# Softmax attention over a masked score matrix: the leaky step as the larger of two exponentials, three of eight units transposed by DMA

## The edit

Units 0, 1 and 2 of a tile are now turned by the DMA (two before), so TensorE transposes five. For units 0 and 1 the leaky step falls away: ScalarE takes the exponential of the plain score (`flat`, SBUF) and that of the score with the steeper slope (PSUM), and VectorE takes the larger of the two. GpSimd does the three remaining leaky pieces whole, and the normalising step of a finished tile moves from VectorE to GpSimd. VectorE's low part stands ahead of its masked maximum and of the new operation in a step. The high part of unit 2 follows right behind its exponential on ScalarE. The turned units are mixed after the others, the third one in the first step of the tile that follows. `turn` has one buffer in place of two.

```diff
@@ -41,7 +41,8 @@
 FLAG_SCORE = 1e15
 FLAG_PART = 32768.0
 UNITS = 8
-TURNED = 2
+TURNED = 3
+PEAKED = 2
...
-        turn = sb("turn", [P, 2, 2 * TURNED * BANK], f16)
+        turn = sb("turn", [P, 2 * TURNED * BANK], f16)
+        flat = sb("flat", [P, PEAKED * BANK], f32)
...
+        def due(j, r, lag, lag_0=None):
+
+            t = 2 * UNITS * j + r
+            if lag_0 is not None and t == lag_0:
+                return 0
+            i, u = divmod(t - lag, UNITS)
+            return i if u == 0 and 0 <= i < TILES and (lag_0 is None or i > 0) else None
+
+        def turn_free(eng, i):
+
+            if not first(i):
+                eng.wait_ge(turned_in[(i - 1) % 2], 16 * ((i - 1) // 2 + 1))
 
...
-        LAST_LEAKY_LAG = 11
         T_LAG = 13
+        PEAK_EXP_LAG = EXP_LAG + 1
+        LARGER_LAG = PEAK_EXP_LAG + 1
...
-                sp.dma_start_transpose(turned[:, s, :, :], turn[:, s, :]).then_inc(turned_in[s], 16)
+                sp.dma_start_transpose(turned[:, s, :, :], turn[:, :]).then_inc(turned_in[s], 16)
...
             def leaky(i, s, c):
-                width = HALF if c < QUARTERS - 1 else BANK
-                part = probs[:, s, HALF * c:HALF * c + width]
-                pool.wait_ge(relu_ready, QUARTERS * i + c + 1)
-                nc.gpsimd.tensor_tensor(part, part, relu[:, c % 2, 0:width], ALU.add).then_inc(leaky_ready, 1)
+                part = probs[:, s, HALF * c:HALF * c + HALF]
+                pool.wait_ge(relu_ready, QUARTERS * HEAD + (QUARTERS - 1) * (i - HEAD) + c)
+                nc.gpsimd.tensor_tensor(part, part, relu[:, c % 2, :], ALU.add).then_inc(leaky_ready, 1)
 
+            def normalise(i, s):
+                pool.wait_ge(rstd_ready, i + 1)
+                if not first(i, 2):
+                    pool.wait_ge(stored[s], 8 * (i - s))
+                settled(pool)
+                nc.gpsimd.tensor_scalar(normed[:, s, :], y[:, s, :], neg_mean[:, s:s + 1], rstd[:, s:s + 1],
+                                        ALU.add, ALU.mult).then_inc(norm_ready, 1)
...
-                    n = g - (UNITS - 3 if is_last(i) else UNITS - 2)
-                    if 0 <= n < TURNED:
-                        mix_turned(i, off % 2, n)
+                    if g >= UNITS - 2:
+                        mix_turned(i, off % 2, g - UNITS + 2)
+                off, g = back_0(j, r, MIX_LAG + UNITS)
+                i = 2 * j + off
+                if g == 0 and exists(i):
+                    mix_turned(i, off % 2, TURNED - 1)
...
-                if u % 2 or first(i, HEAD) or not exists(i):
+                if u % 2 or u == 0 or first(i, HEAD) or not exists(i):
...
+            def exp_flat(i, s):
+
+                act.wait_ge(shift_ready, i + 1)
+                if not first(i, HEAD + 1):
+                    act.wait_ge(larger_ready, PEAKED * (i - HEAD))
+                nc.scalar.activation(flat[:, :], probs[:, s, 0:PEAKED * BANK], ACT.Exp, bias=shift[:, s:s + 1],
+                                     scale=1.0 / SCORE_SCALE).then_inc(flat_ready, 1)
+
             def do_turn_exp(j, r):
 
-                off, g = back_t(j, r, TURN_EXP_LAG)
-                i = 2 * j + off
-                if g >= TURNED or not exists(i):
-                    return
-                s = off % 2
-                wait_leaky(i, 0)
+                for g in range(TURNED):
+                    lag = PEAK_EXP_LAG if g < PEAKED else TURN_EXP_LAG
+                    i = due(j, r, lag + g, TURN_EXP_LAG - 2 + g)
+                    if i is not None and (g < PEAKED or first(i)):
+                        exp_unit(i, i % 2, g)
+
+            def exp_unit(i, s, g):
                 wait_bank(act, i, g)
-                nc.scalar.activation(trans_ps[:, bank(i, g), :], probs[:, s, g * BANK:g * BANK + BANK], ACT.Exp,
-                                     bias=shift[:, s:s + 1], scale=1.0 / SCORE_SCALE).then_inc(turn_exp_ready, 1)
+                part = probs[:, s, g * BANK:g * BANK + BANK]
+                if g < PEAKED and not first(i, HEAD):
+
+                    act.wait_ge(steep_ready, i - HEAD + 1)
+                    bias, scale = steep[:, s:s + 1], (1.0 + KINK) / SCORE_SCALE
+                else:
+                    wait_leaky(i, g * BANK // HALF)
+                    bias, scale = shift[:, s:s + 1], 1.0 / SCORE_SCALE
+                nc.scalar.activation(trans_ps[:, bank(i, g), :], part, ACT.Exp, bias=bias,
+                                     scale=scale).then_inc(turn_exp_ready, 1)
 
             def do_high(j, r):
-                off, g = back_t(j, r, HI_LAG)
-                i = 2 * j + off
-                if not exists(i):
-                    return
-                s = off % 2
+                off, g = back_0(j, r, HI_LAG)
+                i = 2 * j + off
+                if not exists(i) or (g == TURNED - 1 and not first(i)):
+                    return
+                high(i, g)
+                if g == TURNED - 2 and not first(i):
+                    exp_unit(i, off % 2, TURNED - 1)
+                    high(i, TURNED - 1)
+
+            def high(i, g):
+                s = i % 2
                 if g < TURNED:
-                    act.wait_ge(turn_exp_ready, TURNED * i + g + 1)
-                    if not first(i, 2):
-                        act.wait_ge(turned_in[s], 8 * (i - s))
-                    out = turn[:, s, g * BANK:g * BANK + BANK]
+                    if g < PEAKED and not first(i, HEAD):
+                        act.wait_ge(larger_ready, PEAKED * (i - HEAD) + g + 1)
+                    else:
+                        act.wait_ge(turn_exp_ready, TURNED * i + g + 1)
+                    turn_free(act, i)
+                    out = turn[:, g * BANK:g * BANK + BANK]
                 else:
                     act.wait_ge(transposed, UNITS_T * i + g - TURNED + 1)
                     wait_probT(act, i, g)
...
                     do_head_relu(j, r)
+                    do_high(j, r)
                     do_turn_exp(j, r)
-                    do_high(j, r)
                     do_relu(j, r)
                     do_exp(j, r)
...
-            def do_last_leaky(j, r):
-                off, u = back(r, LAST_LEAKY_LAG)
-                i = 2 * j + off
-                if u or first(i, HEAD) or not exists(i):
-                    return
-                dve.wait_ge(relu_ready, QUARTERS * i + QUARTERS)
-                part = probs[:, off % 2, N - BANK:N]
-                nc.vector.tensor_tensor(part, part, relu[:, 1, BANK:HALF], ALU.add).then_inc(last_leaky_ready, 1)
+            def do_larger(j, r, g):
+
+                i = due(j, r, LARGER_LAG + g)
+                if i is None or first(i, HEAD):
+                    return
+                dve.wait_ge(flat_ready, i - HEAD + 1)
+                dve.wait_ge(turn_exp_ready, TURNED * i + g + 1)
+                out = trans_ps[:, bank(i, g), :]
+                nc.vector.tensor_tensor(out, out, flat[:, g * BANK:g * BANK + BANK], ALU.max).then_inc(larger_ready, 1)
...
+                elif step == 2:
+                    dve.wait_ge(shift_ready, i + 1)
+                    nc.vector.tensor_scalar(steep[:, s:s + 1], shift[:, s:s + 1], kink_bias[:, :], None,
+                                            ALU.subtract).then_inc(steep_ready, 1)
...
-                off, u = back_0(j, r, MIX_LAG + (8, 8, 8, 10, 10, 11)[step])
+                off, u = back_0(j, r, MIX_LAG + (10, 10, 10, 12, 12, 13)[step])
...
+                    nc.vector.tensor_scalar(neg_mean[:, s:s + 1], mean_var[:, s, 0:1], -1.0, None,
+                                            ALU.mult).then_inc(eps_added, 1)
...
                     do_tail(j, r, 0)
                     do_head_masked(j, r)
+                    do_tail(j, r, 5)
                     do_low(j, r)
+                    do_larger(j, r, 0)
                     do_tail(j, r, 1)
                     do_tail(j, r, 2)
                     do_tail(j, r, 3)
-                    do_norm(j, r)
                     do_masked(j, r)
-                    do_tail(j, r, 5)
                     do_max(j, r, 1)
                     do_tail(j, r, 4)
-                    do_last_leaky(j, r)
+                    do_max(j, r, 2)
+                    do_larger(j, r, 1)
                     if isinstance(j, int) and j == 0 and r in (4, 6):
                         split_xT(r // 2)
                     if isinstance(j, int) and j == 0 and r == 8:

```

More of the change, by code:

```diff
@@ L102, in graph_attention @@
         shift = sb("shift", [P, 2], f32)
+        steep = sb("steep", [P, 2], f32)
+        neg_mean = sb("neg_mean", [P, 2], f32)
         part_sum = sb("part_sum", [P, 1], f32)
@@ L155, in graph_attention @@
         leaky_ready = sem("leaky_ready")
-        last_leaky_ready = sem("last_leaky_ready")
         max_part_ready = sem("max_part_ready")
@@ L161, in graph_attention @@
         turn_exp_ready = sem("turn_exp_ready")
+        steep_ready = sem("steep_ready")
+        flat_ready = sem("flat_ready")
+        larger_ready = sem("larger_ready")
```

(90 more changed lines are left out.)

## What the kernel has to compute

```python
# x: 4096 x 128 f32, adj: 4096 x 4096 int32 (0 or 1), W: 4 x 128, b: 4
hw = x[None] * W[:, None]
e = leaky_relu(einsum("knd,md->knm", hw, x) + b[:, None, None], 0.2)
alpha = where(adj == 1, e[0], -9e15)   # 2, 3 and 4 would choose e[1] to e[3]
out = layernorm(x + softmax(alpha, axis=-1) @ x)
```

## Where the time went without the edit

| what | value |
|---|---|
| time, median of 3 runs | 460.67 us (460.22 to 461.25) |
| the profiled execution's own time | 462.25 us |
| span of its trace | 460.5 us |
| busy in the window from 200 to 256 us (56 us): PE, DVE, ACT, POOL | 56.00, 55.59, 52.87, 56.00 us |
| POOL L399, 1,024 columns (leaky), mean of one in that window | 2363 ns |
| POOL L399, 512 columns | 1265 ns |
| POOL L392 (mask), mean of one | 1165 ns |
| ACT: L700 (ReLU, 1,024 columns), L733 (exponential, 1,024), L745 (exponential of a turned unit, 512), L763 (high part, 512) | 1145, 1149, 684, 592 ns |
| turn to turned, DMA transposes | 32 |

### One profiled run, no edit

The page is one execution under the profiler, slowest core; times in us unless marked ns, Lnnn a source line. Parts: engine busy times, 40 slices in busy tenths (PEclk is TensorE's granted clock), DMA queues, the critical chain, the costliest instruction groups (busy, mean ns, idle before and its releaser), DMA issues.

```text
span 460.5 us, 11325 instructions
## 1 busy us (share of the span) xinstructions
PE 438.6 (95%) x3648; PEld 329.7 (72%) x3649; DVE 439.5 (95%) x891; ACT 417.3 (91%) x559; POOL 418.0 (91%) x294
## 2 busy tenths in 40 slices
PE   7769899999999999999999999999999999999884
PEld 6337677777777777777777777777777777777673
DVE  4989999999999999999999999999999999999983
ACT  4899899999899999999999999999999999999981
POOL 1659999999999999999999999999999999999820
PEclk9999999999999999999999999999999999999999
DMA  7993758656647765666677665657775676772220
GB/s 220 355 346 70 219 209 219 226 198 184 181 168 234 236 218 198 174 170 201 216 235 236 199 197 175 174 199 231 236 224 200 185 179 178 211 236 51 53 54 21
DMA packets 81527, 88.80 MB, mean 193 GB/s; under 512 B 68416, under 2 KB 76608, under 8 KB 77632
## 3 DMA queue, kind: packets, MB, share of 16 engines
q1 hardware_dynamic: 80800, 88.09, 62.7%
q10 hardware_dynamic: 672, 0.00, 0.1%
HBM read 69.21 MB, written 2.10 MB: 155 GB/s over the span
## 4 chain that ended last, share of the span: by engine, by line
PE 81%; DVE 6%; issue 6%; DMA 2%; ACT 2%; POOL 1%; SPq 1%; DVEq 0%; POOLq 0%; ACTq 0%
PE work_ps L551 22%; PE work_ps L534 16%; PE score_ps L488 11%; PE work_ps L553 11%; PE score_ps L497 11%; PE score_ps L489 11%; DVE probs L923 2%; DMA adj<-in_adj 2%; DVE probT_lo L872 1%; ACT probs L733 1%; DVE probs L890 1%; DVE turn L872 0%; POOL mask L392 0%; DVE normed L1005 0%; ACT probT_hi L763 0%
## 5 line engine op out<-in xcount | busy, mean ns | idle before, releaser
L399 POOL TENSOR_TENSOR probs<-probs,relu 128x1024 f32<-128x1024 f32 x124 | 260.1, 2098 | 9.3 <-ACT relu L700 9.3
L392 POOL TENSOR_SCALAR mask<-adj 128x1024 bf16<-128x1024 int32 x128 | 148.6, 1161 | 13.2 <-DMA adj<-in_adj 13.2
L551 PE MATMUL work_ps<-xparts,probT_hi 128*128 128x257 f16 x768 | 149.6, 274 | 3.7 <-DVE probT_lo L872 3.7
L700 ACT ACTIVATE relu<-probs,relu_bias 128x1024 f32<-128x1024 f32 x124 | 142.0, 1145 | 0.5 <-DVE chunk_max L923 0.5
L553 PE MATMUL work_ps<-xparts,probT_lo 128*128 128x129 f16 x768 | 139.4, 218 | 0.0
L763 ACT ACTIVATE probT_hi<-work_ps 128x512 f16<-128x512 f32 x192 | 113.8, 594 | 23.1 <-PE work_ps L534 20.7
L872 DVE SCALAR_TENSOR_TENSOR probT_lo<-work_ps,probT_hi 128x512 f16<-128x512 f32 x192 | 131.0, 682 | 2.1 <-ACT probT_hi L763 1.5
L534 PEld LDWEIGHTS work_ps<-ident,probs 128*128 128x128 f32 x768 | 95.0, 141 | 35.6 <-ACT probs L733 0.4
L923 DVE CUSTOM_DVE_ANT_0 probs<-score_ps,mask,chunk_max 128x1024 f32<-128x1024 f32 x93 | 118.2, 1271 | 0.0
L534 PE MATMUL work_ps<-ident,probs 128*128 128x128 f32 x768 | 114.9, 273 | 0.1
L733 ACT ACTIVATE probs<-probs,shift 128x1024 f32<-128x1024 f32 x96 | 110.2, 1148 | 0.0
(11 more groups left out here) (75 smaller groups left out, 374.8 us busy)
## 6 DMA issues: line engine op xcount, KB each, us to landing
adj<-in_adj SPq DMA_DIRECT2D x30, 2048.0 KB, 7.8
adj<-in_adj SPq DMA_DIRECT2D x8, 512.0 KB, 9.6
x<-in_x SPq DMA_DIRECT2D x4, 512.0 KB, 8.9
out<-normed SPq DMA_DIRECT2D x32, 64.0 KB, 5.6
turned<-turn SPq DMA_TRANSPOSE x32, 5.5
w_col<-in_L_gnn_W ACTq DMA_DIRECT2D x1, 2.0 KB, 4.6
b_all<-in_L_gnn_b ACTq DMA_DIRECT2D x1, 2.0 KB, 8.1
```

The costliest lines, as they stand in the source:

```text
L392: nc.gpsimd.tensor_scalar(mask[:, s, cols], adj[:, s, cols], -1.0, BIG, ALU.add, ALU.mult).then_inc(mask_ready, 1)
L399: nc.gpsimd.tensor_tensor(part, part, relu[:, c % 2, 0:width], ALU.add).then_inc(leaky_ready, 1)
L551: nc.tensor.matmul(mixed_ps[:, 0:2 * D + 1], hi, xparts[:, m, 0:2 * D + 1], start=begin, stop=False, skip_group_check=True)
L700: nc.scalar.activation(relu[:, c % 2, :], probs[:, off % 2, HALF * c:HALF * c + HALF], ACT.Relu, bias=relu_bias[:, :], scale=KINK).then_in ...
```

## Forecast, written ahead of the run

TensorE was taken to bound the kernel at 12.8 us a tile; with late transfers and bank waits 12.95 us, 0.28 us less over 32 tiles, 9 us in all. Forecast 451 us, between 445 and 460; chance of faster 0.80.

## Measured

The edit saved 0.84% of the run time.

The changed kernel takes 456.95 us (median of 4 runs, 456.1 to 457.58), the kernel before 460.68 us (4 runs): a ratio of 0.9916, 95% interval 0.9903 to 0.9929. It is faster by 3.7 us; 9.7 us were forecast. The span of its trace is 454.8 us, from an execution of 456.55 us.

The account below looks back on a forecast made before the run.

Parts of the forecast that it names:

- its 0.28 us for all 32 tiles: Whole loop: each tile shortens by 0.28 us, from 13.23 to 12.95 us, which over 32 tiles gives 9 us.
- all three engines had to be relieved: Steady tile: TensorE, VectorE and GpSimd have next to no idle time, so a gain needs all three relieved.
- TensorE at 12.8 us a tile: TensorE loses one unit of four transposes, 0.44 us a tile, and at about 12.8 us still sets the end.
- VectorE at 12.6 us a tile: VectorE loses leaky piece and normalising step, gains two maxima and two one-column operations: about 0.6 us less, 12.6 us.
- ScalarE, put near 12.5 us a tile: ScalarE loses one ReLU and gains exponentials of about the same length, so it stays near 12.5 us a tile.
- 12.95 us: Expected steady tile: TensorE's 12.8 us plus some tenths of a microsecond for late transfers and bank waits.
- The turned path, "12.1 us and just hidden": First turned high part through last low part, then a 7 us DMA transfer: a 12.1 us loop with one `turn` buffer.
- The slower rival, a transfer of 8.25 us: Turned path: transfer grows in full proportion, the 13.35 us loop limits every tile, time 464 us; chance of slower 0.13.

## Afterwards

### Why the prediction was half right: the tile shortened as forecast, and the order of DMA issues on SP took half of it back

The main cause of the outcome: a steady tile fell from 13.23 to 12.90 us, which over 26 tiles is worth 8.6 us, but in 12 of these tiles the DMA transpose of the turned units came late and gave 4.2 us back. It came late because on SP it stood behind a store that waited for the normalising step. With nothing changed but the order of these two issues, the kernel took 452.7 us in place of 456.95. That it gets faster was forecast rightly, but 9.7 us were forecast (451 us) and 3.7 us measured. Of the 4.4 us that this account leaves, 0.7 us do not show in the measured times; where they went is open. The forecast also counted its 0.28 us for all 32 tiles; 26 run at the steady pace, for which it makes 7.3 us in place of 9.

**That all three engines had to be relieved: right, and shown for TensorE and VectorE.** In the kernel before, the chain of waits named TensorE only, but VectorE and GpSimd had next to no idle time either. With 0.65 us a tile of transposes left out on TensorE alone, the tile stayed at 13.23 us and one run took 460.46 us, and TensorE waited for VectorE's row maximum 28 times, about once a tile. Among engines that are full at once the chain shows one of several. For GpSimd there is only its busy time, 56.00 of 56 us; no run took work off it alone.

**TensorE at 12.8 us a tile: right.** With VectorE relieved, the tile took 12.81 us. It stayed there when ScalarE was relieved as well, and then ScalarE waited for TensorE and VectorE for ScalarE in nearly every tile, which leaves TensorE; no run relieved TensorE itself there.

**VectorE at 12.6 us a tile: wrong, it is 12.90 us, and this is what a tile takes when no transfer is late.** The forecast took off 1.24 and 0.99 us for the two operations that went, and added 0.67 us for each of two maxima and 0.15 us for each of two one-column operations. Those are whole durations, where starts count: from their start to the next, the two that went were 1.16 and 0.92 us, and a maximum is 0.60 us. But these errors, 0.15 and 0.14 us, cancel by luck. What is missing stands in the small operations. The timeline of VectorE before:

```profile
238.37 0.29 DVE L985 BATCH_NORM_STATS2 stats<-y 128x6 f32<-128x128 f32 x1
238.57 0.20 DVE L957 TENSOR_SCALAR shift<-max_kink,max_part 128x1 f32<-128x1 f32 x1
238.80 0.18 DVE L989 BATCH_NORM_AGGREGATE mean_var<-stats 128x2 f32<-128x6 f32 x1
238.90 0.69 DVE L872 SCALAR_TENSOR_TENSOR probT_lo<-work_ps,probT_hi 128x512 f16<-128x512 f32 x1
```

And in the changed kernel:

```profile
221.64 0.20 DVE L1002 TENSOR_SCALAR shift<-max_kink,max_part 128x1 f32<-128x1 f32 x1
221.88 0.21 DVE L997 TENSOR_SCALAR steep<-shift,kink_bias 128x1 f32<-128x1 f32 x1
222.01 0.68 DVE L912 SCALAR_TENSOR_TENSOR probT_lo<-work_ps,probT_hi 128x512 f16<-128x512 f32 x1
...
224.35 0.28 DVE L1030 BATCH_NORM_STATS2 stats<-y 128x6 f32<-128x128 f32 x1
224.78 0.18 DVE L1034 BATCH_NORM_AGGREGATE mean_var<-stats 128x2 f32<-128x6 f32 x1
224.99 0.15 DVE L1037 TENSOR_SCALAR neg_mean<-mean_var 128x1 f32<-128x1 f32 x1
225.06 0.14 DVE L1039 TENSOR_SCALAR var_eps<-mean_var 128x1 f32<-128x1 f32 x1
```

Before, `shift` stood between `stats` and `mean_var`, and the three took 238.90 - 238.37 = 0.53 us. Now every small operation follows directly on the one whose output it needs: `shift` and `steep` take 0.37 us, `stats`, `mean_var` and `neg_mean` 0.71 us, together 1.08. Of the 0.55 us more, the two new operations, `steep` and `neg_mean`, take only 0.20 us from start to start, less than the 0.30 us forecast; the other 0.35 us is nearly all `stats` (0.43 us to the next start, 0.20 before) and `mean_var` (0.21 us, 0.10 before), which no longer have an operation of another kind to fill the wait behind them. So VectorE loses 2.08 us, gains two maxima of 0.60 us (start to start) and 0.55 us of small operations, and 13.23 - 2.08 + 1.20 + 0.55 = 12.90 us.

That VectorE sets the tile is shown: with the transpose issued first, TensorE waited for VectorE's `y` about once a tile (29 times); with the statistics left out as well, it did so three times, the tile fell to 12.81 us and the time from 452.7 to 450.73 us. With half of the plain exponential left out on ScalarE instead, the tile stayed at 12.90 us and the time at 452.33 us, though ScalarE, put near 12.5 us a tile by the forecast, had been busy for 51.32 of 51.60 us, 12.83 us a tile. The error on VectorE is small, 0.09 us a tile against TensorE's limit, since the forecast had rounded up to 12.95 us anyway.

**The turned path, "12.1 us and just hidden": this is the step that failed.** This loop runs from the first high part of a tile to the landing of its transpose, and must be shorter than a tile, since the next high part needs the one `turn` buffer. The forecast added the time from the first high part to the last low part (5.1 us) to the transfer (7 us) and took the transfer to start at once. The parts came out smaller: 4.6 us (227.23 to 231.80 us) and 5.1 us at the median, 6.5 at most. What was missing is 2.4 us between them, in which SP held the transpose behind the store. Before, the store had been issued 2.3 us ahead of the transpose (232.88 and 235.20 us); the change made it late, as it moved the normalising step to GpSimd and the end of the tile two steps later. Which of the two moves did more, no run separates. The loop became 4.6 + 2.4 + 5.1 = 12.1 us at the median, the forecast's figure by luck, as three errors cancel. But in the 11 tiles with transfers of 6.1 to 6.5 us it was 13.1 to 13.6 us, longer than a tile. The forecast allowed for late transfers with 0.15 us a tile over TensorE's 12.8 us, but this was used up by VectorE; they then cost another 4.2 / 26 = 0.16 us.

**The slower rival, a transfer of 8.25 us: refuted for the changed kernel.** With half again as many bytes the transfer took 5.1 us at the median and 6.5 us at most; and with the transpose issued first, transfers up to 8.0 us were hidden. Two of 8.7 and 8.8 us, in the run with VectorE and ScalarE relieved too, were not: ScalarE waited 0.1 and 0.2 us behind them.

**What part the single buffer had.** With a second `turn` buffer and the late issue left as it was, the kernel took 454.61 us: the buffer decides whether a late transfer reaches the next tile's high part, but TensorE still waited for the turned units themselves.

Two things stay open: why the transfers are long (6 us and more) in some stretches of tiles and short (under 5 us) in others, and how much of the 2.3 us by which the time fell when ScalarE was relieved on top of VectorE (450.73 to 448.41 us) is owed to it: in the two traces nearly 1 us is there before the first masked maximum.

### What to carry to other kernels

When an operation moves to another engine or to a later step, look at who waits for its result in a written order, and at what stands behind that waiter: a store that nobody needs soon held up a transfer that the next tile needed, and it showed only where the transfer was long as well. When several engines are full, sum each one from start to start, with the small dependent operations in their order, and test the limit by taking work off one engine at a time; an engine without idle time need not be the one that sets the pace.

### What the runs showed of the hardware

- A small VectorE operation that needs the one just before it starts 0.03 to 0.15 us after that one's end (`stats` ends at 224.63, `mean_var` starts at 224.78 us and ends at 224.96, `neg_mean` starts at 224.99 us), while one that needs nothing from it starts some 0.08 us before the end (225.06 against 224.99 + 0.15). The Trainium skill ("VectorE: DVE Perf Modes", section "The DRAIN you can't avoid") found that a semaphore between chained copies costs nothing extra. Here the order of small dependent operations does cost time, 0.35 us a tile; as no run takes a semaphore away, its own share is not shown.
- VectorE's normalising step, 128 columns, took 0.99 us beside a GpSimd operation and ended with it (at 232.63 us, GpSimd's addition at 232.55), and 0.34 us at the end of the kernel before, where GpSimd had no more to add (442.11 us); on GpSimd it takes 0.45 us. The Trainium skill ("SBUF — State Buffer", section "SBUF: two separate sides") has VectorE and GpSimd share a port pair that one of them locks for a whole instruction; these durations agree with it.
- The DMA transpose took no longer for three units (5.1 us median) than for two (5.5 us), and 6.2 us when it was issued some 2.4 us earlier in the tile. On SP it stood behind a store that waited for its data: ready at 179.42 us, it was issued at 181.78 us; with the two exchanged, it was issued 0.09 us after the last low part (191.40 and 191.49 us).
